# First expert layer in fp32r products with alternating pairs of accumulation banks, and a new order of ScalarE's work in the self attentions

**Trace summary.** How to read it: one execution, slowest core, us unless ns; L and a number is a source line. 1 busy time by engine, 2 the same in 40 slices (tenths; PEclk the granted TensorE clock), 3 DMA queues, 4 the chain that set the end, 5 groups by cost and what they waited for, 6 DMA issues and landing times.

```text
span 1077.7 us, 19266 instructions
## 1 busy us (share of the span) xinstructions
PE 1009.7 (94%) x6720; PEld 824.0 (76%) x6720; DVE 700.7 (65%) x1638; ACT 599.0 (56%) x1342; POOL 320.6 (30%) x284
## 2 busy tenths in 40 slices
PE   6788899999999999999999999998999998679987
PEld 4454788988988988888888898895577784457757
DVE  4843878878878878887888887871221126654387
ACT  3533766766766676676676676670133333425464
POOL 8203043233323313313314324310311125510041
PEclk9999999999999999999999999999999998899999
DMA  5000001011011010010100100000235570059100
GB/s 140 2 30 30 28 30 58 29 34 52 29 43 42 29 53 32 33 53 29 56 29 29 57 29 29 29 1 1 74 84 161 161 212 1 2 172 259 29 1 19
DMA packets 25581, 59.47 MB, mean 55 GB/s; under 512 B 2980, under 2 KB 16292, under 8 KB 25540
## 3 DMA queue, kind: packets, MB, share of 16 engines
q1 hardware_dynamic: 25540, 58.91, 17.7%
HBM read 58.44 MB, written 0.46 MB: 55 GB/s over the span
## 4 chain that ended last, share of the span: by engine, by line
PE 76%; DVE 13%; issue 4%; ACT 3%; POOL 2%; DMA 1%; SPq 1%; DVEq 0%; POOLq 0%; ACTq 0%
PE psum L1359 12%; PE psum L1351 7%; PE psum L1367 6%; PE psum L1369 6%; PE psum L1368 6%; PE psum L1353 6%; PE psum L1352 6%; PE psum L1498 5%; PE psum L1486 5%; DVE work L968 3%; PE psum L1442 2%; PE psum L1458 2%; PE psum L1540 2%; PE psum L1560 2%; DVE pTB_lo L984 2%
## 5 line engine op out<-in xcount | busy, mean ns | idle before, releaser
L968 DVE TENSOR_REDUCE work<-psum 128x1 f32<-128x500 f32 x336 | 224.8, 676 | 103.9 <-PE psum L1353 103.9
L686 ACT ACTIVATE work<-psum,work 128x500 f32<-128x500 f32 x336 | 223.3, 680 | 46.4 <-DVE work L970 46.4
L1359 PEld LDWEIGHTS psum<-ident_sb,work 128*125 128x125 f32 x1344 | 193.8, 187 | 22.8
L1359 PE MATMUL psum<-ident_sb,work 128*125 128x128 f32 x1344 | 196.6, 273 | 0.0
L1351 PE MATMUL psum<-cT_hi,q_hi 128*128 128x500 f32 x336 | 152.6, 454 | 11.1 <-ACT work L686 8.7
L693 ACT ACTIVATE pTB_hi<-psum 125x512 fp32r<-125x512 f32 x192 | 111.4, 599 | 79.2 <-PE psum L1359 76.8
L1353 PE MATMUL psum<-cT_hi,q_lo 128*128 128x500 f32 x336 | 130.8, 389 | 0.0
L1352 PE MATMUL psum<-cT_lo,q_hi 128*128 128x500 f32 x336 | 130.5, 389 | 0.0
L693 ACT ACTIVATE pTA_hi<-psum 125x512 fp32r<-125x512 f32 x144 | 86.3, 599 | 72.2 <-PE psum L1359 70.0
L984 DVE TENSOR_TENSOR pTB_lo<-psum,pTB_hi 125x512 fp32r<-125x512 f32 x192 | 119.8, 680 | 4.9 <-ACT pTB_hi L693 4.9
L502 POOL CAST cn_hi<-craw 125x768 fp32r<-125x768 f32 x32 | 26.4, 826 | 221.3 <-PE psum L1369 119.9
(11 more groups left out here) (239 smaller groups left out, 1786.6 us busy)
## 6 DMA issues: line engine op xcount, KB each, us to landing
craw<-ctx_in SPq DMA_DIRECT2D x16, 750.0 KB
ctraw<-ctxT_in SPq DMA_DIRECT2D x16, 750.0 KB, 4.2
ect<-ctxT_in SPq DMA_DIRECT2D x16, 750.0 KB, 6.9
ecr<-ctx_in SPq DMA_DIRECT2D x16, 672.0 KB
w1s<-w_in SPq DMA_DIRECT2D x8, 256.0 KB, 3.5
w2s<-w_in SPq DMA_DIRECT2D x8, 256.0 KB, 2.9
ecr<-ctx_in SPq DMA_DIRECT2D x16, 78.0 KB
fw_sb<-fw_in SPq DMA_DIRECT2D x2, 512.0 KB, 5.1
```

The lines of the kernel that those rows point to most:

```text
L686: A.activation(prow[t % 2][:, c * CW:(c + 1) * CW], bank[c][:, 0:CW], ACT.Exp, bias=nmax[:, t % 2:t % 2 + 1], accum_out=csum[:, t, c:c + 1 ...
L968: V.reduce_max(cmax[:, t % 2, c:c + 1], bank[c][:, 0:CW], AX.X).then_inc(chunk_max, 1)
L1359: ins = T.transpose(bank[3 + c][0:KW, j * P:(j + 1) * P], prow[t % 2][:, (CB * c + j) * KW:(CB * c + j + 1) * KW], ident[:])
```

**Old kernel.**

| quantity | before |
|---|---|
| median of 3 runs | 1076.96 us (1076.36 to 1078.78) |
| profiled execution, own time | 1079.63 us |
| its span in the trace | 1077.7 us |
| TensorE busy | 1009.7 us, 94% |
| VectorE busy | 700.7 us, 65% |
| ScalarE busy | 599.0 us, 56% |
| GpSimd busy | 320.6 us, 30% |
| mean granted TensorE clock | 0.982 of full speed |
| chain that ended last: TensorE | 76% of the span |
| chain that ended last: VectorE | 13% of the span |

**Computes.**

```python
def _L0_ffn_ref(x, Wg, W1, W2):          # E = 8 experts, D = 128, F = 512
    h = x.reshape(-1, d)
    logits = h @ Wg.T
    scores, idx = jax.lax.top_k(logits, 2)
    scores = jax.nn.softmax(scores.astype(jnp.float32), axis=-1).astype(x.dtype)
    up = jnp.einsum('nd,edf->enf', h, W1)
    act = jax.nn.silu(up)
    out = jnp.einsum('enf,efd->ned', act, W2)
    sel = jnp.take_along_axis(out, idx[:, :, None], axis=1)
    y = jnp.sum(scores[:, :, None] * sel, axis=1)
    return y.reshape(b, t, d)
...
x = x + _L0_attn_ref(_layernorm(x), ...)
x = x + _L0_xattn_ref(_layernorm(x), ctx_1024, ...)
x = x + _L0_ffn_ref(_layernorm(x), L0_ffn_Wg, L0_ffn_W1, L0_ffn_W2)
x = x + _L1_attn_ref(_layernorm(x), ...)
...
```

**Modification.**

- The products of the first expert layer are made in fp32r. Tokens (z), both weight matrices and the hidden values are split into a rounded part (hi) and a remainder (lo), and each product is the sum of hi x hi, hi x lo and lo x hi in one bank. GpSimd splits the weights, ScalarE and VectorE the tokens and the hidden values.
- SiLU is written back into its PSUM bank; ScalarE (three of four) or VectorE (one of four) copies out the rounded part, and VectorE subtracts.
- The down product now has w2 as TensorE's weights and the hidden values as the moving operand, and its result is feature-major. Two pairs of banks (4, 5 and 6, 7) take the experts by turns. Down products come two chunks behind the up products.
- The gate weights are spread over the partitions by 64 transposes into the other pair of banks and copied out by ScalarE; VectorE multiplies by them. The sum over the experts is held in YT, transposed back once and added to X by VectorE.
- The router's logits come ahead of the up products. The first weights are loaded earlier, the dummy products (keep_warm(19)) behind the layer are gone, and several load semaphores are merged into one.
- In both self attentions ScalarE evicts the transposed probabilities of pair i before the exponential of pair i+1.

```diff
+            sp.wait_ge(oB_psum, BATCH)
             for s in range(2):
                 nc.sync.dma_start(w1s[s][:], a["w1"][s]).then_inc(we_loaded[s], DMA)
                 nc.sync.dma_start(w2s[s][:], a["w2"][s].rearrange("(c p) d -> p c d", p=P)).then_inc(we_loaded[s], DMA)
+            sp.wait_ge(y_psum, 2)
+            nc.sync.dma_start(wgT[:], a["wgT"]).then_inc(wc_loaded, DMA)
...
-            for i in range(1, E0 // 2):
-                for s in range(2):
-                    sp.wait_ge(up_act, 16 * i + 8 * s - 8)
-                    nc.sync.dma_start(w1s[s][:], a["w1"][2 * i + s]).then_inc(we_loaded[s], DMA)
-                for s in range(2):
-                    sp.wait_ge(down_psum, 2 * (2 * i + s - 2) + 2)
-                    nc.sync.dma_start(w2s[s][:], a["w2"][2 * i + s].rearrange("(c p) d -> p c d", p=P)).then_inc(we_loaded[s], DMA)
-                load_keys(i - 1)
-                load_rows(i - 1)
+            for e in range(2, E0):
+                s = e % 2
+                sp.wait_ge(w_lo, 2 * (e - 2) + 1)
+                nc.sync.dma_start(w1s[s][:], a["w1"][e]).then_inc(we_loaded[s], DMA)
+                sp.wait_ge(w_lo, 2 * (e - 2) + 2)
+                nc.sync.dma_start(w2s[s][:], a["w2"][e].rearrange("(c p) d -> p c d", p=P)).then_inc(we_loaded[s], DMA)
+                if s:
+                    load_keys(e // 2 - 1)
+                    load_rows(e // 2 - 1)
+            sp.wait_ge(down_psum, 2 * CHUNKS)
...
+            def split_w1(e):
+                s = e % 2
+                pool.wait_ge(we_loaded[s], 2 * DMA * (e // 2 + 1))
+                if e >= 2:
+                    pool.wait_ge(up_psum, 2 * FC * (e - 1))
+                G.tensor_copy(w1h[s][:], w1s[s][:]).then_inc(w_hi, 1)
+                pool.wait_ge(w_hi, 2 * e + 1)
+                G.tensor_tensor(w1l[s][:], w1s[s][:], w1h[s][:].bitcast(F32), ALU.subtract).then_inc(w_lo, 1)
+            def split_w2(e):
+                s = e % 2
+                if e >= 2:
+                    pool.wait_ge(down_psum, 2 * FC * (e - 1))
+                G.tensor_copy(w2h[s][:], w2s[s][:]).then_inc(w_hi, 1)
+                pool.wait_ge(w_hi, 2 * e + 2)
+                G.tensor_tensor(w2l[s][:], w2s[s][:], w2h[s][:].bitcast(F32), ALU.subtract).then_inc(w_lo, 1)
+            pool.wait_ge(y_psum, 2)
+            split_w1(0)
             rsqrt()
             pool.wait_ge(ln_out, 4 * PAIRS)
-            for t in hact:
-                G.memset(t[:, :, :, SEQ:SLOT], 0.0).then_inc(constants_set, 1)
-            G.memset(att[1]["v"][:], 0.0).then_inc(constants_set, 1)
-            with pool.Fori(0, E0) as e:
-                for h in range(2):
-                    pool.wait_ge(down_scaled, 2 * e + h + 1)
-                    G.tensor_tensor(quad(X, h), quad(X, h), ytmp[h].rearrange("p t d -> p (t d)"), ALU.add).then_inc(down_added, 1)
+            split_w2(0)
+            split_w1(1)
+            split_w2(1)
+            for e in range(E0):
+                if e == 1:
+                    G.memset(att[1]["v"][:], 0.0).then_inc(constants_set, 1)
+                if e + 2 < E0:
+                    split_w1(e + 2)
+                if 1 <= e < E0 - 1:
+                    for h in range(2):
+                        pool.wait_ge(down_scaled, 2 * e + h + 1)
+                        G.tensor_tensor(halves(YT, h), halves(YT, h), ytmp[h], ALU.add).then_inc(down_added, 1)
+                        pool.wait_ge(down_added, 2 * e + h - 1)
+                if e + 2 < E0:
+                    split_w2(e + 2)
...
+                        if rounded:
+                            A.activation(z_hi[:, HALF * h:HALF * (h + 1), :], bank[h][:].rearrange("p (a b) -> p a b", b=SLOT)[:, :, 0:SEQ],
+                                         ACT.Copy).then_inc(z_hi_ready, 1)
...
                 for i in range(PAIRS):
+                    transposed(i)
                     if i < PAIRS - 1:
                         exponentials(i + 1)
-                    transposed(i)
...
-            def silu(i, s, chunks=range(FC)):
-                for f in chunks:
-                    for h in range(2):
-                        n = 8 * s + 2 * f + h
-                        act.wait_ge(up_psum, 16 * i + n + 1)
-                        A.activation(hact[s][:, f, HALF * h:HALF * (h + 1), 0:SEQ], half_bank(n % 4), ACT.Silu).then_inc(up_act, 1)
-            silu(0, 0)
-            silu(0, 1, range(FC // 2))
-            act.wait_ge(gap0, 1)
-            A.activation(gate0["e"][:], gate0["d"][:], ACT.Exp).then_inc(gap0_exp, 1)
-            silu(0, 1, range(FC // 2, FC))
-            with act.Fori(1, E0 // 2) as i:
-                for s in range(2):
-                    silu(i, s)
+            to_d_major(rounded=True)
+            def hi_of(n):
+                g, h = n // 2, n % 2
+                if n % 4 == 3:
+                    return
+                if g >= HR:
+                    act.wait_ge(down_psum, 2 * (g - HR) + h + 1)
+                act.wait_ge(up_act, n + 1)
+                A.activation(h_hi[g % HR][:, h, :], bank[n % 4][:, 0:HCOLS], ACT.Copy).then_inc(h_hi_act, 1)
+            def silu(n):
+                act.wait_ge(up_psum, n + 1)
+                A.activation(bank[n % 4][:, 0:HCOLS], bank[n % 4][:, 0:HCOLS], ACT.Silu).then_inc(up_act, 1)
+            def spread_gate(e):
+                for h in range(2):
+                    act.wait_ge(wb_psum, 2 * e + h + 1)
+                    if e >= 2:
+                        act.wait_ge(down_scaled, 2 * (e - 2) + h + 1)
+                    A.activation(wb[e % 2][:, HALF * h:HALF * (h + 1), :],
+                                 bank[6 - 2 * (e % 2) + h][:].rearrange("p (a b) -> p a b", b=SLOT)[:, :, 0:SEQ], ACT.Copy).then_inc(wb_ready, 1)
+            for g in range(CHUNKS + LAG):
+                if g < CHUNKS:
+                    for n in range(2 * g, 2 * g + 2):
+                        silu(n)
+                    for n in range(2 * g, 2 * g + 2):
+                        hi_of(n)
+                if g == 3:
+                    act.wait_ge(gap0, 1)
+                    A.activation(gate0["e"][:], gate0["d"][:], ACT.Exp).then_inc(gap0_exp, 1)
+                if g >= LAG and (g - LAG) % FC == FC - 1:
+                    spread_gate((g - LAG) // FC)
...
+            for h in range(2):
+                dve.wait_ge(z_hi_ready, h + 1)
+                V.tensor_tensor(z_lo[:, HALF * h:HALF * (h + 1), :], bank[h][:].rearrange("p (a b) -> p a b", b=SLOT)[:, :, 0:SEQ],
+                                z_hi[:, HALF * h:HALF * (h + 1), :].bitcast(F32), ALU.subtract).then_inc(z_lo_ready, 1)
+            def split_hidden(g):
+                for h in range(2):
+                    n = 2 * g + h
+                    o, hi, lo = bank[n % 4][:, 0:HCOLS], h_hi[g % HR][:, h, :], h_lo[g % HR][:, h, :]
+                    if g >= HR:
+                        dve.wait_ge(down_psum, 2 * (g - HR) + h + 1)
+                    if n % 4 == 3:
+                        dve.wait_ge(up_act, n + 1)
+                        V.tensor_copy(hi, o).then_inc(h_hi_dve, 1)
+                        dve.wait_ge(h_hi_dve, n // 4 + 1)
+                    else:
+                        dve.wait_ge(h_hi_act, 3 * (n // 4) + n % 4 + 1)
+                    V.tensor_tensor(lo, o, hi.bitcast(F32), ALU.subtract).then_inc(h_lo_ready, 1)
...
+            top_two(gate0, E0, lambda: split_hidden(0))
...
-            def scale_expert(e, wait):
+            for g in range(1, 4):
+                split_hidden(g)
+            def weights0():
+                dve.wait_ge(gap0_exp, 1)
+                link(V.tensor_scalar(gate0["k"][:], gate0["e"][:], 1.0, None, ALU.add))
+                link(V.reciprocal(gate0["w1"][:], gate0["k"][:]))
+                link(V.tensor_tensor(gate0["w2"][:], gate0["e"][:], gate0["w1"][:], ALU.mult))
+                mix(gate0, E0).then_inc(gate0_ready, 1)
+            def scale_expert(e):
                 for h in range(2):
-                    dve.wait_ge(down_psum, 2 * e + h + 1)
-                    if wait:
-                        dve.wait_ge(down_added, 2 * e + h - 1)
-                    V.tensor_tensor(ytmp[h], bank[4 + h][:].rearrange("p (t d) -> p t d", d=D),
-                                    gate0["w"][:, 4 * h:4 * h + 4, ds(e, 1)].to_broadcast([P, PAIRS // 2, D]),
-                                    ALU.mult).then_inc(down_scaled, 1)
-            scale_expert(0, False)
-            with dve.Fori(1, E0) as e:
-                scale_expert(e, True)
-            layer_norm(X, (Z,), update=lambda h: dve.wait_ge(down_added, 2 * E0 - 1 + h))
+                    dve.wait_ge(down_psum, 2 * FC * e + 2 * FC - 1 + h)
+                    dve.wait_ge(wb_ready, 2 * e + h + 1)
+                    if e >= 2:
+                        dve.wait_ge(down_added, 2 * (e - 2) + h + 1)
+                    o = ytmp[h] if e else halves(YT, h)
```

(184 more changed lines are left out.)

13 lines of the change are left out of this document (1 added, 12 removed).

**Predicted.** The prediction took TensorE to bound the first expert layer. It summed 1077 - 24 (layer products) + 9 (given back at start, end and next stage) - 2.5 (self attentions) = 1059.5 us, range 1051 to 1069.

**Outcome.** Change in run time: -1.8%.

The kernel after takes 1056.36 us (median; 1056.12 to 1062.13) against 1077.87 us: ratio 0.9823, 95% interval 0.9804 to 0.9843, that is 17 to 21 us less. The profiled execution's span is 1054.7 us, where before had 1077.7 us.

The account below looks back on a forecast made before the run.

Parts of the forecast that it names:

- 24 us less on TensorE: First expert layer: 384 fp32r products at 77 us plus 64 gate transposes at about 7 us, 84 us against 108.5.
- an estimate of 0.20 us for a product of 448 columns: First expert layer: fp32r product spacing, estimated from 0.18 us at 384 columns and 0.22 us at 500 in the trace.
- 5 us given back at the start, 2.5 us at the end: First expert layer: start waits for rounded tokens and the gate chain; end adds sums, transposes them back, adds to X.
- 1.5 us lost in the next stage without the dummy products: Stage behind the first expert layer: perhaps 1.5 us given back because the dummy products are gone.
- 2.5 us from the order in the self attentions: Both self attentions together: taking the 0.59 us eviction from behind the 0.83 us exponential helps once in two pairs, 2.5 us.
- The other side, at 1,120 us: First expert layer: bank pairs do not overlap, 32 chunks last 144 us, kernel about 1,120 us; slower was given 0.05.

**Why the prediction was right, and which term was too small.**

**The main cause.** The time fell because TensorE bounds the first expert layer and three fp32r products of 448 columns take 0.61 us (one every 0.2025 us) where one fp32 product of the same columns takes 0.75 us. With one fp32 product put in place of the three, and every split, eviction, bank and order left as it is, the layer takes 116.79 us instead of 100.49 us, against 117.66 us before: nearly all of the layer's 17.2 us is gone. The kernel then takes 1077.31 us (ratio to before 1.0008, interval 0.9992 to 1.0023), some 20 us more. Beyond the layer's 16.3 us, 4.1 us of that lie, in the profiled execution, in the second self attention, which this edit does not touch and where TensorE was granted less clock (0.88 against 0.91). The new layout, with hidden values as the moving operand, sums in two pairs of banks and gate weights spread over the partitions, is by itself worth about 1 us (116.79 us against 117.66 us before). With it the products run without a gap: from 787 to 851 us TensorE is busy for 64.00 of 64.00 us. What fp32r products would give in the old layout is not shown: no run has them there. The rest of the gain is the new order of ScalarE's work in the self attentions, about 5.5 us.

**24 us less on TensorE**, by fp32r products in place of fp32 ones and after the transposes of the gate weights. Right in size. It rested on an estimate of 0.20 us for a product of 448 columns. Measured are 0.2025 us, 77.8 us for 384 products. The eight groups of gate transposes take about 0.87 us each, 7.0 us. Together 84.8 us stand against 108.5 us of before, 23.7 us less. But the 108.5 us hold some 1.7 us of the lower clock level, which the sum did not set apart: the layer's first 16 up instructions took 7.86 us before, the next 16 took 6.12 us.

**5 us given back at the start, 2.5 us at the end**, for the wait of the first products for rounded operands and for adding and transposing the sums. Right in size. From the first sum with X to the first up product it takes 8.91 us against 7.99; from there to the end of the last down product 88.7 us for 84.8 us of work. So the start costs about 4.8 us. About 1.5 us of it is no wait but the lower clock level, which the prediction does not name: the first twelve products start 0.34 us apart on average (772.28 to 776.00 us; granted clock 0.63 from 772.28 to 776.86 us). It nearly cancels the 1.7 us of before, and that is luck. The end, from the last product to the first statistics of the layer norm, takes 2.84 us against 0.74: 2.1 us. The layer as a whole was forecast 16.5 us shorter and is 17.2 us shorter (100.49 us against 117.66).

**1.5 us lost in the next stage without the dummy products** (the `keep_warm(19)` that the change takes out). Too small in the trace: the way to the next scores takes 18.07 us against 15.37, at a granted clock of 0.72 against 1.00. But no run shows that the dummies would have given it back: with 19 of them put in again this way took 16.03 us, the second attention 42.40 us instead of 39.10, and the kernel 1057.78 us, no difference from 1056.36 us within the intervals. Nor do they always hold the clock: in the kernel before with the new order alone, which has them, the same way took 16.97 us at 0.90. In the Trainium skill's page "TensorE: Matmul & The Clock Gate" (Part 1, What's actually happening) the throttled state is the default and activity releases it; the trace of the kernel after agrees as far as the rows go, since the fall follows 4.90 us in which TensorE had waited for the layer norm.

**2.5 us from the order in the self attentions**, where ScalarE now evicts the transposed probabilities of a pair of sequences before the next pair's exponential. The term that was mis-sized: the order is worth about 5.5 us. Alone in the kernel before it gave 1070.37 us (ratio 0.9949, interval 0.9932 to 0.9966), and put back in the kernel after it cost about as much (1060.97 us). The mechanism was right: the exponential of 0.83 us stood ahead of the eviction in the chain of the first attention, and with the new order a pair of sequences takes 3.33 us there, all of it VectorE's, where two took 7.16 to 7.17. The first attention gains 1.6 us (35.03 to 33.43 us, both with no transposes at the lower clock level; the 36.50 us of the profiled execution of before had such). The second takes 44.3 and 44.4 us with the old order and 39.1, 39.4, 42.4 and 43.2 us with the new one, in six executions.

Two things in the second attention are not in the prediction's sum. With the old order GpSimd's addition to X (2.31 and 2.32 us) and three evictions of 0.49 to 0.59 us stand in the chain in both executions; with the new one none of them does in any of the four. And the clock differs: the spread of the new order's times follows stretches at the lower clock level, such as eight score instructions that take 1.77 us instead of 0.98.

The chains allow an estimate of either share. From VectorE's first reciprocal on the second attention's chain to the last transposes of probabilities, the new order takes 22.97 us where no TensorE step of that chain is at the lower level (893.02 to 915.99 us, in the kernel with the dummies put back). The other three come to 22.96 to 22.98 us once what their slowed steps take beyond the usual is subtracted. The old order comes in the same way to 24.65 us (25.31 less 0.66, before) and 24.63 us (25.18 less 0.55, with the order put back). So the schedule is worth about 1.7 us there and 1.6 us in the first attention, some 3.3 us together. The other 2 us or so go with a clock that fell less often with the new order. Whether the order brings this about stays open: no run held the clock.

**The other side, at 1,120 us, did not come.** It needed the two pairs of banks not to overlap, so that every chunk takes its whole chain. VectorE (621 ns a subtraction) and ScalarE (529 ns a SiLU, 544 ns a copy) finish a chunk's evictions while TensorE is on the neighbouring chunks; all that TensorE waited for VectorE's lo parts ahead of an up product is 0.6 us, in the first chunks, and ahead of a down product nothing.

The sum with the measured terms is 17.2 - 2.7 + 5.5 = 20 us less (the first two from the profiled executions, the third from the medians); the ratio gives 17 to 21 us. The forecast of 17.5 us was short mainly by the attentions.

**What to carry to other kernels.**

Where TensorE bounds a stage of fp32 products, three fp32r products with wide moving operands can be the cheaper way: here 0.61 us against 0.75 us at 448 columns, as long as the splits run on engines that have room. VectorE and ScalarE then go from 21 and 41 us of work to 70 us each in the layer, so count their passes per chunk first, and give the chain of evictions a second chunk and a second pair of banks to hide behind. In a stage where ScalarE alternates between two chains, put the eviction that frees the next step ahead of the larger instruction that waits for a slower engine anyway: here that took the eviction out of the chain and 1.6 us out of the first self attention. Where TensorE's clock moves between executions, as in the second self attention (39.1 to 43.2 us with the same order), compare steps at the same clock level before putting a difference down to the schedule.

**What the runs showed of the hardware that was not expected.**

At the start of the layer three small VectorE instructions of 0.23 us stretched to 1.00, 0.52 and 1.07 us. Timeline of VectorE in the kernel after (start, duration):

```profile
772.72 0.22 DVE L980 TENSOR_REDUCE g_m1c<-g_valc 128x8 f32<-128x64 f32 x1
772.97 1.00 DVE L981 TENSOR_TENSOR g_eqc<-g_valc,g_m1c 128x64 f32<-128x64 f32 x1
774.01 0.52 DVE L982 TENSOR_TENSOR g_keyc<-g_eqc,g_rankc 128x64 f32<-128x64 f32 x1
774.56 0.22 DVE L983 TENSOR_REDUCE g_kc<-g_keyc 128x8 f32<-128x64 f32 x1
774.81 1.07 DVE L984 TENSOR_TENSOR g_oh1c<-g_keyc,g_kc 128x64 f32<-128x64 f32 x1
...
777.49 0.23 DVE L981 TENSOR_TENSOR g_eqc<-g_val2c,g_m2c 128x64 f32<-128x64 f32 x1
```

Timeline of GpSimd at the same time:

```profile
772.62 1.27 POOL L565 TENSOR_TENSOR w1l<-w1s,w1h 128x512 fp32r<-128x512 f32 x1
773.84 0.61 POOL L571 CAST w2h<-w2s 128x512 fp32r<-128x512 f32 x1
774.53 1.27 POOL L573 TENSOR_TENSOR w2l<-w2s,w2h 128x512 fp32r<-128x512 f32 x1
```

Each of the three has two inputs in SBUF and ends within 0.1 us of a GpSimd instruction that splits weights; the reductions with one input between them keep their 0.22 us, and the same instruction at 777.49 us, with GpSimd idle, takes 0.23 us. The Trainium skill's page "SBUF — State Buffer" (SBUF: two separate sides) calls the port pair that VectorE and GpSimd share an exclusive lock, held for a whole instruction, which a VectorE instruction with two SBUF inputs takes part in; the trace agrees. All three stand on the chain, from the choice of gates to the first lo parts, and make it about 1.9 us longer. What they cost the kernel is not shown: TensorE worked on the first products meanwhile and then waited 0.34 us for lo parts at 776.86 us, and no run moved the splitting of the weights. The subtractions of the hidden values, with one input in PSUM, keep their 0.62 us beside GpSimd.

The granted clock moved between executions of kernels with the same attention (0.84 to 0.91 in the second self attention with the new order). In the one profiled execution with the 19 dummy products in the wait behind the layer, the fall stood in the next stage instead (1.00 and then 0.84, where the kernel after has 0.72 and then 0.91).
